# Four chained passes on eight cores: pass boundaries without a full barrier, gate and up chunks of the fourth pass inside the last attention step, and its weights converted in DRAM

## The edit

Four things are changed together.

- In the last step of the third pass, chunks 0 to 11 of the first stripe of the fourth pass run in slots 3, 6 to 11, 14 and 15 and in the tail, through the third pass's four PSUM banks. Their SiLU is computed as a tanh on ScalarE and two `scalar_tensor_tensor` on VectorE. The fourth pass starts at chunk 12.
- In steps 0 to 5 of the third pass, GpSimd starts twelve DMAs, DRAM to DRAM, int32 to bf16, of a quarter of gate, up or down each. The loads into SBUF then read bf16, in pieces of 3, 3, 6, 6 and 6 chunks; the last piece of gate and up and all of down follow the end of the third pass.
- Passes 1 and 2, and 2 and 3, meet without most of the `wait_ended` calls. VectorE mixes the first stripe of pass 2 before the last outputs of pass 1, and TensorE starts pass 3 with a wait for its first banks only.
- q, k and v of a stripe are projected in halves (q, k, then the other half of each), so that scores wait for half of the rotated q and k at slot 0 and for the rest at slot 4. In pass 2, transposes of the next x tiles are spread differently.

```diff
@@ L0Ffn.dve: pass 2 starts, pass 1 ends
+        last = 4 * NSTRIPE - 1
         for c in range(0, NCH, 2):
             self.dve_d(e, 0, c, c + 2)
             self.dve_mix_r(e, 0, c, c + 2)
-        self.dve_stats_in(e, 4)
+            if c == 2:
+                self.prev.dve_w(e, last)
+        self.prev.dve_final(e, last - 1)
         e.wait_ge(self.s_mu[1], 16)
         self.dve_mix_k(e, 0, 0, NCH)
+        self.prev.dve_final(e, last)
+        self.st.leave(e, "dve")
+        self.dve_stats_in(e, 4)
@@ L0Ffn.sp / act / dve_carry
-        self.st.wait_ended(e, "sp", self.k)
...
-        self.st.wait_ended(e, "act", self.k)
+        e.wait_ge(self.prev.s_wmm, 8 * NSTRIPE)
...
-                self.st.wait_ended(e, "dve", self.k)
+                e.wait_ge(self.prev.s_vmm, 8 * NSTRIPE)
@@ L1Attn.pool
+            if s == NSTRIPE - 1:
+                e.wait_ge(self.s_cv, 16 * 12)
+                e.wait_ge(self.s_mm, self.g_v(s, 3, 1) + 1)
+                e.wait_ge(self.s_rot, 4 * NSTRIPE)
+                for i in range(3):
+                    self.next.pool_w_in(e, i)
+                self.next.pool_w_gate(e, 3)
...
-            if s == NSTRIPE - 1:
-                e.wait_ge(self.s_mm, self.g_v(s, 3, 1) + 1)
-                e.wait_ge(self.s_rot, 4 * NSTRIPE)
-                for b in range(2):
-                    self.next.pool_w_in(e, b)
+            if s < 6:
+                for i in (2 * s, 2 * s + 1):
+                    self.next.pool_convert(e, i, self.s_cv)
             self.pool_params_out(e, 4 * s)
             self.pool_out(e, 4 * s)
+        e.wait_ge(self.s_smm, 16 * NSTRIPE)
+        self.next.pool_w_up(e, 3)
@@ L1Attn.pe_scores
-        if j == 0:
-            e.wait_ge(self.s_rot, 4 * s + 4)
+        if j in (0, 4):
+            e.wait_ge(self.s_rot, 4 * s + (2 if j == 0 else 4))
@@ L1Attn.pe_fill / act_fill / dve_fill
+    def pe_fill(self, e, hc):
+        nx = self.next
+        nx.pe_gate(e, 0, hc, self.ring.take(e, ("g", hc), nx.s_sil, hc + 1))
+        nx.pe_up(e, 0, hc, self.ring.take(e, ("u", hc), nx.s_ha, hc + 1))
...
+        e.activation(nx.silu[hc % 2], self.ring.bank(("g", hc)), AF.Tanh,
+                     scale=0.5 / 127.0).then_inc(self.s_th, 1)
...
+        e.scalar_tensor_tensor(sl, sl, 1.0, self.ring.bank(("g", hc)),
+                               ALU.add, ALU.mult).then_inc(nx.s_sil, 1)
...
+        e.scalar_tensor_tensor(nx.hact[hc], sl, 0.5 / 127.0,
+                               self.ring.bank(("u", hc)),
+                               ALU.mult, ALU.mult).then_inc(nx.s_ha, 1)
@@ L1Attn.pe (same order for act)
-        self.prev.pe_psum_read(e)
+        self.prev.pe_first_banks_read(e)
...
+                for hc in self.slot_fill(s, j):
+                    self.pe_fill(e, hc)
@@ L1Ffn
+    PIECES = ((0, 384), (384, 768), (768, 1536), (1536, 2304), (2304, 3072))
+    FIRST = 12
+    def pool_convert(self, e, i, sem):
+        w, b = i // 4, i % 4
+        q = ((slice(None), slice(b * 768, b * 768 + 768)) if w < 2 else
+             (slice(b * 768, b * 768 + 768), slice(None)))
+        src = self.cd[("l1f_wgT", "l1f_wuT", "l1f_wdT")[w]]
+        dst = self.cd[("wg16", "wu16", "wd16")[w]]
+        e.dma_start(dst[q], src[q]).then_inc(sem, 16)
...
     def pool(self, e):
         self.st.wait_ended(e, "pool", self.k)
-        for b in range(2, 4):
-            self.pool_w_in(e, b)
+        self.pool_w_in(e, 4)
         for b in range(4):
             self.pool_w_out(e, b)
...
     def act(self, e):
-        self.st.wait_ended(e, "act", self.k)
         for s in range(NSTRIPE):
-            for hc in range(self.NHC):
+            for hc in range(0 if s else self.FIRST, self.NHC):
...
     def dve(self, e):
-        self.st.wait_ended(e, "dve", self.k)
```

More of the change, by code:

```diff
@@ L913, in pool, with pe_first_banks_read @@
         self.pool_out(e, n - 1)
+    def pe_first_banks_read(self, e):
+        assert [self.ring.order[i][:2] for i in range(-8, -4)] == [
+            ("v", 29), ("v", 29), ("r", 31), ("r", 31)]
+        assert len(self.ring.order) % 8 == 0
+        e.wait_ge(self.s_out, 60)
+        e.wait_ge(self.s_rs, 64)
     def pe_psum_read(self, e):
@@ L1038, in act @@
                     self.act_xn(e, n + 8 + co // 4)
-                if more and s >= 1 and co in (4, 7):
-                    self.act_x(e, n + 8 + co // 7)
+                if more and s >= 1 and co == 5:
+                    self.act_x(e, n + 8)
             self.act_square(e, s, NCH - 1)
@@ L1058, in act @@
                     self.act_xn(e, n + 11)
-                if more and t < 3:
-                    self.act_x(e, n + 9 + t)
+                if more:
+                    self.act_x(e, n + 8 + t)
                 if t >= 2:
@@ L1251, in order @@
     def order(self):
[L1253 to L1260, removed]
+        for g in range(24):
+            yield "d", g
+            if g in (7, 9, 11, 13):
+                yield "x", 4 + (g - 7) // 2
         for s in range(NSTRIPE):
@@ L1264, in order @@
                 yield from (("d", g) for g in self.slot_dense(s, j))
+                for hc in self.slot_fill(s, j):
+                    yield from (("g", hc), ("u", hc))
+        yield from (("g", 9), ("u", 9), ("g", 10), ("u", 10))
         for t in (2, 3):
             yield "o", NSTRIPE - 1, t
+        yield from (("g", 11), ("u", 11))
         for t in (2, 3):
@@ L1280, in slot_tr, with slot_fill @@
         return []
+    @staticmethod
+    def slot_fill(s, j):
+        if s + 1 < NSTRIPE or j not in (3, 6, 7, 8, 9, 10, 11, 14, 15):
+            return []
+        return [(3, 6, 7, 8, 9, 10, 11, 14, 15).index(j)]
     def slot_dense(self, s, j):
@@ L1290, in slot_dense @@
         if j < 4:
-            return [self.g_q(s + 1, co) for co in (2 * j, 2 * j + 1)]
+            f, c = (self.g_k if j >= 2 else self.g_q), 2 * (j % 2)
+            return [f(s + 1, co) for co in (c, c + 1)]
         if j < 10:
-            return [self.g_k(s + 1, co) for co in (2 * j - 12, 2 * j - 11)]
+            f, c = (self.g_k if j >= 8 else self.g_q), 4 + 2 * (j % 2)
+            return [f(s + 1, co) for co in (c, c + 1)]
         t = j - 10 if j < 12 else j - 12
@@ L1522, in pe @@
     def pe(self, e):
-        self.prev.pe_psum_read(e)
+        self.prev.pe_first_banks_read(e)
         e.wait_ge(self.s_T, self.N0 + 4)
[L1525 to L1533, removed]
+        for half in range(2):
+            for co in range(4 * half, 4 * half + 4):
+                self.pe_qk(e, 0, co, 0, self.g_q(0, co))
+                if half and co == 5:
+                    self.pe_x(e, 7)
+            for co in range(4 * half, 4 * half + 4):
+                self.pe_qk(e, 0, co, D, self.g_k(0, co))
+            if not half:
+                self.pe_x(e, 4)
+            for t in (2 * half, 2 * half + 1):
+                for eh in range(2):
+                    self.pe_v(e, 0, t, eh)
+                if not half:
+                    self.pe_x(e, 5 + t)
         for s in range(NSTRIPE):
@@ L1550, in pe @@
                         e.wait_ge(self.s_T, self.N0 + 4 * s + 8)
-                    for co in (2 * j, 2 * j + 1):
-                        self.pe_qk(e, s + 1, co, 0, self.g_q(s + 1, co))
+                    for co in (2 * (j % 2), 2 * (j % 2) + 1):
+                        if j < 2:
+                            self.pe_qk(e, s + 1, co, 0, self.g_q(s + 1, co))
+                        else:
+                            self.pe_qk(e, s + 1, co, D, self.g_k(s + 1, co))
                 elif 4 <= j < 6 and s >= 1:
@@ L1556, in pe @@
                 elif 6 <= j < 10 and nxt:
-                    for co in (2 * j - 12, 2 * j - 11):
-                        self.pe_qk(e, s + 1, co, D, self.g_k(s + 1, co))
+                    for co in (4 + 2 * (j % 2), 5 + 2 * (j % 2)):
+                        if j < 8:
+                            self.pe_qk(e, s + 1, co, 0, self.g_q(s + 1, co))
+                        else:
+                            self.pe_qk(e, s + 1, co, D, self.g_k(s + 1, co))
                 elif 10 <= j < 12 and nxt:
@@ L1625, in act_exp, with act_fill @@
         ins.then_inc(self.s_exp, 1)
-    def act(self, e):
-        self.st.wait_ended(e, "act", self.k)
[L1629 to L1639, removed]
+    def act_fill(self, e, hc):
+        nx = self.next
+        e.wait_ge(nx.s_gmm, hc + 1)
+        if hc >= 2:
+            e.wait_ge(nx.s_ha, hc - 1)
+        e.activation(nx.silu[hc % 2], self.ring.bank(("g", hc)), AF.Tanh,
+                     scale=0.5 / 127.0).then_inc(self.s_th, 1)
+    def act(self, e):
+        e.wait_ge(self.prev.s_rmm, 8 * NSTRIPE)
+        for half in range(2):
+            for co in range(4 * half, 4 * half + 4):
+                self.act_raw(e, 0, 2 * half, co, self.g_q(0, co))
+                if not half:
+                    self.act_xn(e, 4 + co)
+                elif co == 5:
+                    self.act_xT(e, 7, self.ring.bank(("x", 7)))
+            for co in range(4 * half, 4 * half + 4):
```

(72 more changed lines are left out.)

141 lines of the change are left out of this document (76 added, 65 removed).

## What the kernel has to compute

```python
# x: 16 sequences of 2048 tokens, D = 1024
x = x + ln(L0_attn(ln(x)))  # causal attention without softmax, 16 heads, biases
x = x + ln(L0_ffn(ln(x)))   # xr, xk = mixes of x and x_prev (the token before);
                            # r * (relu(xk @ Wk.T)**2 @ Wv.T), r = sigmoid(xr @ Wr.T)
x = x + ln(L1_attn(ln(x)))  # qkv, rope on q and k, causal softmax attention
                            # in blocks of 256, 16 heads, out @ Wout.T
x = x + ln(L1_ffn(ln(x)))   # int32 weights / 127, hidden width 3072:
                            # (silu(x @ Wg.T) * (x @ Wu.T)) @ Wd.T
```

## The kernel as it stood

| what | value |
|---|---|
| time, median of 3 runs | 2893.86 us (2736.08 to 3116.71) |
| profiled execution | 2760.25 us, span of its slowest core 2758.7 us |
| spans of the 8 cores | 2719.6 to 2758.7 us |
| TensorE (PE) busy | 2592.7 us, 94% of the span |
| DVE, ACT, POOL busy | 1300.2, 1143.6, 604.7 us |
| DMA | 264.92 MB, mean 96 GB/s |

### Profiler output for the unedited kernel

How to read it: one execution, slowest core, us unless ns; L and a number is a source line. 1 busy time by engine, 2 the same in 40 slices (tenths; PEclk the granted TensorE clock), 3 DMA queues, 4 the chain that set the end, 5 groups by cost and what they waited for, 6 DMA issues and landing times.

```text
span 2758.7 us, 47829 instructions; the slowest of 8 cores (2719.6 to 2758.7 us)
## 1 busy us (share of the span) xinstructions
PE 2592.7 (94%) x16352; PEld 1282.2 (46%) x16352; DVE 1300.2 (47%) x2229; ACT 1143.6 (41%) x1859; POOL 604.7 (22%) x1003
## 2 busy tenths in 40 slices
PE   6999999977999998999999996799999999999998
PEld 3445555533444443555555553344444444444443
DVE  1445555556666634677777764223223232323222
ACT  4334454434554634777777773112121212112110
POOL 2122222212555541122222222200001010100000
PEclk8889999988999999999999997899999999999999
DMA  9323343323554535234333427861101010111101
GB/s 190 96 85 102 110 112 108 109 85 107 146 169 145 157 112 123 85 108 123 105 98 106 123 78 137 173 137 42 62 31 62 31 69 28 70 41 69 39 24 46
DMA packets 97594, 264.92 MB, mean 96 GB/s; under 512 B 9680, under 2 KB 40528, under 8 KB 97360
## 3 DMA queue, kind: packets, MB, share of 16 engines
q1 hardware_dynamic: 44016, 151.23, 17.7%
q0 software_dynamic: 53344, 110.64, 16.6%
HBM read 220.41 MB, written 67.11 MB: 104 GB/s over the span
## 4 chain that ended last, share of the span: by engine, by line
PE 81%; POOL 5%; issue 3%; ACT 3%; DMA 3%; DVE 2%; DVEq 2%; POOLq 1%; SPq 0%; ACTq 0%
PE p_pg L1930 24%; PE p_pd L1946 12%; PE p_pj L480 9%; PE p_pj L1424 6%; PE p_pj L501 4%; PE p_pj L582 4%; PE p_pj L1435 4%; PE p_pj L1448 3%; PE p_pj L223 2%; PE p_pj L930 2%; POOL c_xt L318 2%; PE p_pj L957 2%; PE p_ppt L1487 1%; PE p_psc L1477 1%; DMA xmid<-c_xt 1%
## 5 line engine op out<-in xcount | busy, mean ns | idle before, releaser
L1930 PE MATMUL p_pg<-p_xnT,p_wg 128*128 128x512 bf16 x1536 | 364.5, 380 | 24.3 <-ACT p_sl L1878 22.8
L1930 PE MATMUL p_pg<-p_xnT,p_wu 128*128 128x512 bf16 x1536 | 363.4, 379 | 0.0
L1878 ACT ACTIVATE p_sl<-p_pg 128x512 f32<-128x512 f32 x192 | 114.5, 597 | 533.7 <-PE p_pg L1930 533.7
L1895 DVE TENSOR_TENSOR p_hrest<-p_pg,p_sl 128x512 bf16<-128x512 f32 x160 | 110.6, 691 | 400.6 <-PE p_pg L1930 400.6
L186 POOL TENSOR_SCALAR c_ve<-c_mvo 128x1 f32<-128x1 f32 x128 | 54.2, 424 | 1101.6 <-DVE c_mvo L261 1100.9
L1946 PE MATMUL p_pd<-p_wd,p_hrest 128*128 128x512 bf16 x1280 | 286.7, 379 | 0.0
L175 DVE BATCH_NORM_STATS2 c_sti<-c_xl 128x6 f32<-128x512 f32 x252 | 161.0, 681 | 199.6 <-DMA c_xl<-x_in 118.0
L1424 PE MATMUL p_pj<-p_xnT,p_wqkv 128*128 128x512 bf16 x1024 | 240.7, 390 | 14.3 <-ACT p_raw L1585 9.6
L1930 PEld LDWEIGHTS p_pg<-p_xnT,p_wg 128*128 128x128 bf16 x1536 | 150.4, 98 | 207.0 <-issue 26.9
L1930 PEld LDWEIGHTS p_pg<-p_xnT,p_wu 128*128 128x128 bf16 x1536 | 150.5, 98 | 181.9 <-issue 1.3
L186 POOL TENSOR_SCALAR c_ve<-c_mvi 128x1 f32<-128x1 f32 x128 | 51.4, 402 | 779.7 <-DVE c_mvi L180 768.3
(11 more groups left out here) (120 smaller groups left out, 4176.5 us busy)
## 6 DMA issues: line engine op xcount, KB each, us to landing
xmid<-c_xt POOLq DMA_DIRECT2D x96, 512.0 KB, 3.3
c_xl<-xmid SPq DMA_DIRECT2D x96, 512.0 KB, 4.2
c_xt<-xmid SPq DMA_DIRECT2D x96, 512.0 KB, 3.7
c_xt<-x_in SPq DMA_DIRECT2D x34, 512.0 KB, 4.4
p_swp<-p_raw SPq DMA_DIRECT2D x128, 128.0 KB, 3.0
y<-c_xt POOLq DMA_DIRECT2D x32, 512.0 KB, 3.0
c_xl<-x_in SPq DMA_DIRECT2D x30, 512.0 KB, 6.1
p_wqkv<-l1a_wqkvT POOLq DMA_DIRECT2D x6, 1024.0 KB, 12.3
```

Source lines behind the costliest of these rows:

```text
L1878: e.activation(self.silu[hc % 2], self.pg[(2 * hc) % 4], AF.Silu, scale=1.0 / 127.0).then_inc(self.s_sil, 1)
L1895: e.tensor_tensor(self.hact[hc], self.pg[(2 * hc + 1) % 4], self.silu[hc % 2], ALU.mult).then_inc(self.s_ha, 1)
L1930: ins = e.matmul(bank, w[hc // 6][:, o:o + 128], self.xnT[:, c * 512:(c + 1) * 512], start=(c == 0), stop=(c == NCH - 1))
```

## Forecast, written ahead of the run

The prediction took TensorE to bound the kernel, with gains only where passes meet: 40 + 25 + 12 - 7 = 70 us off the profiled 2760 us gave 2690 us, with 2645 to 2745 in 8 cases of 10.

## Timing with the edit

The kernel now needs 0.93% less time.

The changed kernel takes 2713.02 us in the median (2705.68 to 3066.07 in 7 runs), the kernel before 2740.8 us in 7 runs beside it. The ratio is 0.9907, 95% interval 0.9886 to 0.9928: about 25 us less. The profiled execution took 2712.76 us, with spans of 2684.5 to 2711.2 us.

A forecast was written before the change was run, and what follows sets the result against it.

The forecast's parts named there:

- the 2% that was held likeliest: Whole kernel: faster by over 2%, chance 0.60; within 2% had 0.33, slower by over 2% 0.07.
- Third to fourth boundary: Where pass 3 meets pass 4: moved matmuls, a higher clock and the barrier's lost wait, less waits for weights, gain 40 us.
- The moved matmuls: Twelve of 24 gate and up chunks, 41 us, move from pass 4 into a pass 3 step that leaves room.
- The clock: Last step of pass 3: the moved matmuls should also lift TensorE's clock; no separate size given.
- The waits for weights: After pass 3: the last gate and up piece and all of down load late, so TensorE waits; no separate size.
- First to second boundary: Where pass 1 meets pass 2: the xr wait, some later stalls and the clock together gain 25 us.
- the wait for mixed xr: Between passes 1 and 2: a 19.9 us wait should vanish, as VectorE mixes before the last outputs.
- Second to third boundary: Where pass 2 meets pass 3: 12 us gained of the 30 us TensorE loses there.
- The conversions: Six steps of pass 3, DMA share 0.36: added traffic delays stores and swaps, costing 7 us.
- The other side that was feared: Six steps of pass 3: conversions hold stores and rope swaps, 20 us lost in each, giving 2810 us.
- The base: The profiled execution's 2760 us, counted from because three earlier times spread too far for their median to serve.

## Review

### Why the prediction was right in direction and far too high in size

The forecast was 2690 us, 70 us off a base of 2760 us, from 40 us at the boundary of passes 3 and 4, 25 at that of 1 and 2, 12 at that of 2 and 3, less 7 for the conversions. Measured were 2713.02 us against 2740.8, a ratio of 0.9907. The time lies in the range of 2645 to 2745, but the gain is under the 2% that was held likeliest.

The main cause of the outcome, in one sentence: filling the last attention step and opening the start of the fourth pass, with bf16 loads, took 41.0 us away (191.2 to 150.2 us from the first scores of step 7 to the first down matmul), the conversions, started in pairs late in a step, put 16.9 us back into the steps (539.4 to 556.3), and the two early boundaries gave only 4.2 us.

- **Third to fourth boundary: the sum was right, in part by luck.** Forecast 40 us, measured 41.0. The moved matmuls, 41 us at full clock, were the largest part of that forecast, but with the fill alone taken out the stretch takes 171.0 us, so they are worth 20.8, half of it. The clock rose in the step as expected (0.93, without the fill 0.67, on one core), yet the step became 9.5 us longer, and TensorE then waits 8.6 us at the start of the fourth pass, which it does not without the fill. The other 20.2 us are the start without the barrier and with bf16 loads; with int32 loads put back, 14.2 of the 41 come back. The waits for weights that were set against the gain did not come. The 8.6 us, where 22.8 stood, are ScalarE's: it waits 14.58 us for the parameters of a tile, which GpSimd computes after its drain and the last weight loads.
- **First to second boundary: the wrong step was to count the wait for mixed xr as the end of the matter.** 25 us were forecast, 19.9 of them for that wait. It all but vanished (22.6 us over the span, now 1.7), and the first r matmul comes 14.4 us sooner. But the first stripe takes 78.9 us instead of 71.6, and the later ones 3.8 us more together, so 3.3 us are left. ScalarE and TensorE meet the normalized x of the new pass in their fixed order, and its parameters come from GpSimd, which first stores the old pass's last tile and drains for 5 us. With the statistics and parameters of those tiles ahead of the last store and the drain behind them, the first stripe fell from 79.2 to 73.1 us: shown. The cause of the 3.8 us stays open.
- **Second to third boundary: 12 us forecast, 0.9 measured.** The forecast took it as 12 of the 30 us that TensorE loses there, without a wait to go by. With both early boundaries closed again, the stretch up to the first scores takes 111.0 us; open, 105.8; in the kernel before 106.7. So opening it was worth 5 us, and something that the changed kernel keeps there costs 4; the new order of the halves of q, k and v is the likely cause, but it was not taken out alone. Moving ScalarE's normalizations behind the evictions did not help (108.1 us): the wait went to the transposes, and VectorE waited 9.55 us for the load of a tile. That the loads set the pace there is read from the trace; it was not tried by itself.
- **The conversions: the mechanism was named, the term was mis-sized.** 7 us were priced for delayed stores and swaps; 16.9 were measured in this execution, and up to 31 in another with the pair (571.8 us, against 540.6 without conversions on the same chip). It is shown that two conversions started together late in a step do it, and not their bytes: without conversions the steps take 540.6 us, with the same twelve apart 540.4, and the whole then takes 0.9806 of the kernel before instead of 0.9907. That is about 28 us, more than the 16 of the median core, because the pairs also hold some cores longer than others (543.8 to 567.9 us for these steps, apart 536.8 to 542.6) and the slowest one counts. A mean DMA share of 0.36 said nothing of when the transfers lie. The other side that was feared, 20 us in each of six steps, did not come; over the seven steps to step 7 the loss is 2 to 5 us a step. Which of the transfers that meet the pair weighs most was not separated, but the slow loads of x alone do not cost it: they land in 7.2 us with the pair and in 6.3 with the conversions apart, against 3.7 before. They stand on SyncE's queue, the conversions on GpSimd's. The Trainium skill, "DMA: Bandwidth & Descriptors", section "Issuing engines are not separate DMA queues", says that transfers started by different engines run on the same 16 DMA engines and interleave; by that rule the queue a conversion stands on does not shield the others' loads, and the trace agrees.
- **The base.** 2760 us was one execution in which two cores reached pass 2 some 24 us after the others; the median of more runs is 2740.8. That the forecast time, 23 us too low, is nearer than the forecast gain, 42 us too high (70 against 28), is luck: the base, 20 us too high, made up for about half of it.

### What to carry to other kernels

When a barrier is opened, follow each engine's fixed order to the next thing from the other side of it: small work of a slow engine (parameters, a drain) that stands behind the old stage's last output becomes the new wait. A wait that a trace shows at a boundary is not yet the gain: here 22.6 us of waits for the mixed xr went, and 3.3 us were won. The same goes for the work itself: chunks moved into a stage that leaves room can lengthen it, and here half of their 41 us was won. Start background transfers one at a time when short dependent transfers run beside them: here two at once cost 16.9 us and one at a time nothing. The mean DMA share did not tell the two apart (0.60 and 0.58); VectorE's waits for the swaps did (22.3 and 17.4 us on one core, 12.0 before).

### What was not expected of the hardware

Conversions of 1536 KB started in pairs took 25.3 us (gate) and 27.5 us (up) to land on one core, and 17.1 and 17.7 us when started apart; those of down, 18.4 and 14.3 us, differ less. Started in pairs, they made the steps of the third pass vary by 15 us between three executions (556.3 to 571.8) and by 24 us between the cores of one; apart, or absent, the steps took 540.4 to 542.1 us in three executions. GpSimd's drain right after it had started a store took 5 us, and nothing else on that engine began meanwhile; moved 8 us behind the store, it still took 4.08 us.
